# A recommendation tower on one core: vectors kept slot by slot, and a product that reads them with a step of 512 elements

## The chip, the cores and the metric

One core of one Trainium2 chip. The metric is the device time of one execution in microseconds, the median of several. Lower is better.

## The reference

For 512 samples, 26 fields each pick one row of 128 numbers from a table of their own. With a dense vector these make 27 vectors per sample. All pairs of them are multiplied, and a small network of three layers follows:

```python
e = stack([tbl_f[ids[:, f]] for f in range(26)], axis=1)      # 512 x 26 x 128
combined = concatenate([e, dense[:, None, :]], axis=1)        # 512 x 27 x 128
z = einsum('bfd,bgd->bfg', combined, combined)[:, f < g]      # 512 x 351
h = concatenate([z, dense], axis=1)                           # 512 x 479
h = maximum(h @ W_top1 + b_top1, 0)                           # 479 x 512
h = maximum(h @ W_top2 + b_top2, 0)                           # 512 x 256
y = h @ W_top3                                                # 256 x 1
```

## The kernel before

The batch is four tiles of 128 samples. The kernel needs every vector with its 128 numbers down the partitions. It gets them in two ways.

**Look-ups.** Twelve small tables (1000 or 1250 rows) are loaded whole. Their fields are worked in six couples of two. Couples 0 to 2 have 8 chunks of table rows and serve all 512 samples; couples 3 to 5 have 10 chunks and serve samples 128 to 511 only (their first 128 samples are gathered instead). For each couple TensorE spreads the ids over all partitions (`widen`, a product with a one-column selector), ScalarE saves them (`save_wide`, tile `ids_wide`), and VectorE compares them with a row number per chunk (`make_onehot`, ring `onehot` of 7). ScalarE rounds the table to fp32r (`make_high`) and VectorE subtracts to get the rest (`low`, L421). TensorE multiplies `high` and `low` with the one-hot rows (`look_up`, L259: 4 products per chunk), and ScalarE saves the result to `known` (`save_look_up`, L495). VectorE makes three one-hot rows of a couple, then its two `low` tiles, then the other rows; it may run 7 rows ahead of `chunk_done`.

**Gathers.** All other vectors (14 per sample; 20 for the first tile) come by 62 indirect DMAs of GpSimd into `rows`, with samples down the partitions. TensorE transposes them in groups of four or two (`turn_first`, `turn`, L288 and L295) and ScalarE saves them (`save_first`, `save_turn`, L506 and L512).

**Sample order.** `vecs` is one tile of 128 samples x 27 slots, sample by sample. `save_turn` writes its slots into it directly; `place` (L501) copies the looked-up slots and the dense one from `known`, where they lie slot by slot (512 samples each), into `vecs`: it reads them with a step of 512 elements between slots. `gram` (L315) then takes 27 adjacent numbers per partition as both operands of a 27 x 27 product for each sample, four samples side by side in the four column groups of the array.

**The network.** VectorE transposes the products in 32 x 32 blocks (`dots`, L428) and packs the 351 pairs (L444), TensorE transposes them in three chunks (`turn_pairs`, L323), they are copied to `pairs_t` (L452 on VectorE, L526 on ScalarE), and `layer1` (L329), `dense` (L304), `layer2` (L343), `layer3` (L351) follow, with `h1` saved by L455 and L530, `h2` by L517, `y` by L522.

The order on each engine is written out by hand. TensorE works couples 0 to 5 with the first tile's `turn` calls between them and its `gram` in four parts inside couple 4. Then for each tile: `turn_pairs(t)`, `turn(t+1, 0)`, `layer1(t)`, the three other `turn(t+1, u)`, and then `gram(t+1)` in four parts between `layer2(t)` and `dense(t+1)`. `vecs` has one buffer, so ScalarE's `place(t+1)` follows the last `gram(t)`.

Of the kernel before, what the change touches and what calls it, by code (L numbers as in the profile page):

```python
# [43 lines left out]
WIDE = 3  # L44
RING = 7
AHEAD = 3

# [7 lines left out]
JQ = P // 4  # L55
QB = JQ // 2
# [34 lines left out]

def slot(i):
    return i if i < NE else i + 1


def build(nc, ids_gather, ids_onehot, xt, tabs, tables, w1, w2, small, out):
    with ExitStack() as ctx:
# [7 lines left out]
        pick = sb("pick", [NO, NO], F32R)  # L105
        row_ids = sb("row_ids", [P, 2, MAX_CHUNKS])
        ids_rows = sb("ids_rows", [P, NL + TILES * NG], I32)
        ids_in = sb("ids_in", [NO, BATCH], I32)
        ids_flat = sb("ids_flat", [NO, BATCH], F32R)
# [36 lines left out]
        wide_made = sem("wide_made")  # L146
        wide_ready = sem("wide_ready")
        high_ready = sem("high_ready")
        low_ready = sem("low_ready")
        onehot_ready = sem("onehot_ready")  # L150
# [4 lines left out]
        known_placed = sem("known_placed")  # L155
# [13 lines left out]
        h_cols = [slice(n * P, (n + 1) * P) for n in range(4)]  # L169

# [25 lines left out]
        def _(sp):  # L196
# [22 lines left out]
        def _(pool):  # L219
# [8 lines left out]
            def gather(field, at, landed):  # L228
                nc.gpsimd.indirect_dma_start(rows[:, at, :], None, tables[field],  # L229
                                             bass.IndirectOffsetOnAxis(ap=ids_rows[:, at:at + 1], axis=0)  # L230
                                             ).then_inc(landed, 16)

            pool.wait_ge(ids_first_landed, 16)
            for u in range(NFIRST):
                for i in FIRST_GROUPS[u]:
                    gather(LATE_FIELDS[i], i, first_landed[u])
            for t in range(TILES):
                if t == 1:
                    pool.wait_ge(ids_rest_landed, 16)
                for u in range(NGROUPS):  # L240
                    if t > 0:

                        pool.wait_ge(rows_landed[u], t * 16 * len(GROUPS[u]))
                    for i in GROUPS[u]:
                        gather(GATHER_FIELDS[i], NL + t * NG + i, rows_landed[u])

        @block.tensor
        def _(pe):
            def widen(c):
# [3 lines left out]
                for f in range(2):  # L253
                    mm = nc.tensor.matmul(gram_ps[:, f, :], pick[:, 2 * c + f:2 * c + f + 1].to_broadcast([NO, P]),  # L254
# [7 lines left out]
            def look_up(c, between=None):  # L262
# [3 lines left out]
                for k in range(AHEAD):  # L266
                    pe.wait_ge(onehot_ready, CHUNK0[c] + k + 1)
# [3 lines left out]
                for k in range(n):  # L271
                    if k + AHEAD < n:
                        pe.wait_ge(onehot_ready, CHUNK0[c] + k + AHEAD + 1)
# [6 lines left out]
                    if between is not None:  # L280
                        between(k)
# [17 lines left out]
            def rows_at(t, i):  # L299
                return rows[:, NL + t * NG + i, :]  # L300

            def dense(t, ns):
                for n in ns:
                    nc.tensor.matmul(mlp_ps[:, n // N1_DVE, h_cols[n % N1_DVE]], w1_sb[:, PAIR_CHUNKS, n * P:(n + 1) * P],  # L304
                                     known[:, DENSE, bass.ts(t, P)], start=(n % N1_DVE == 0), stop=False,
                                     skip_group_check=True)

            def gram(t, b, part):

                pe.wait_ge(known_placed, t + 1)  # L310
                pe.wait_ge(turn_saved, t * NGROUPS + (NFIRST + NGROUPS))
                for q in range(part * QB // 2, (part + 1) * QB // 2):
                    for j in range(4):
                        v = vecs[:, j * JQ + b * QB + q, :]
                        mm = nc.tensor.matmul(gram_ps[32 * j:32 * j + SLOTS, b, q * SLOTS:(q + 1) * SLOTS],  # L315
                                              v, v, start=True, stop=True)
                if b == 1 and part == 1:
# [7 lines left out]
            def layer1(t):  # L325
                for c in range(PAIR_CHUNKS):
                    pe.wait_ge(pairs_saved[c], t + 1)
                    for n in range(N1):
# [31 lines left out]
            widen(2)  # L360
            turn_first(0)
            look_up(1)
            widen(3)
# [19 lines left out]
            for t in range(TILES - 1):  # L383
                turn_pairs(t)
                turn(t + 1, 0)
                layer1(t)
                for u in range(1, NGROUPS):
                    turn(t + 1, u)
                gram(t + 1, 0, 0)
                layer2(t, range(0, 2))  # L390
                gram(t + 1, 0, 1)
                layer2(t, range(2, N1))
                gram(t + 1, 1, 0)
                dense(t + 1, range(0, 2))
                gram(t + 1, 1, 1)
                dense(t + 1, range(2, N1))
                layer3(t)
            turn_pairs(TILES - 1)
            layer1(TILES - 1)
            layer2(TILES - 1, range(N1))  # L400
            layer3(TILES - 1)

        @block.vector
        def _(dve):
            copy = nc.vector.tensor_copy

            def make_onehot(c, k):
                at = CHUNK0[c] + k
                if at >= RING:
                    dve.wait_ge(chunk_done, at - RING + 1)  # L410
                nc.vector.tensor_scalar(onehot[:, at % RING, :, samples(c)], ids_wide[:, c % WIDE, :, samples(c)],  # L411
                                        row_ids[:, (CHUNKS[c] - 8) // 2, k:k + 1], None, ALU.is_equal
                                        ).then_inc(onehot_ready, 1)

            def make_look_up(c):
                dve.wait_ge(wide_ready, c + 1)
# [6 lines left out]
                for k in range(AHEAD, CHUNKS[c]):  # L423
                    make_onehot(c, k)
# [24 lines left out]
            def save_layer1(t):  # L449
                for c in range(2):  # L450
# [9 lines left out]
            copy(pick[:], ident[0:NO, 0:NO]).then_inc(pick_ready, 1)  # L460
# [14 lines left out]
        def _(act):  # L475
            copy = nc.scalar.copy
            act.dma_start(ids_in[:], ids_onehot).then_inc(ids_in_landed, 16)
            table_dma(act, 1)

            def save_wide(c):  # L480
                act.wait_ge(wide_made, c + 1)
                if c >= WIDE:
                    act.wait_ge(onehot_ready, CHUNK0[c - WIDE + 1])
# [147 lines left out]
```

## Time and profile before

| | |
|---|---|
| time, median of 3 runs | 123.67 us (123.67 to 127.39) |
| the profiled execution | 123.67 us, span 121.8 us |
| granted TensorE clock | 1.000 |
| busy TensorE, weight loads, VectorE, ScalarE, GpSimd | 102.5, 84.3, 64.0, 50.9, 68.4 us |
| read from memory | 13.04 MB |

The span runs from the first to the last instruction; the time of the execution is 1.87 us longer. Busy times overlap, and a TensorE instruction's time includes its latency, so starts of consecutive instructions say more than durations.

### The profile page before, as it was taken

The numbers are of one execution on the slowest core, as the hardware profiler recorded it, in microseconds if no ns is written. First come the engines' busy times: TensorE is split into PE (matmuls) and PEld (weight loads), VectorE is DVE, ScalarE is ACT, GpSimd is POOL, SyncE is SP. The second block draws the span as 40 slices with busy tenths as digits, with TensorE's granted clock in tenths as the row PEclk, the third lists the DMA queues.
The fourth block names the chain that finished last, engine by engine and source line by source line (L and its number), as shares of the span: only waits on it lengthen the run. The fifth ranks groups of instructions, "written<-read, shape, count | busy, mean of one in ns | idle before, by whom it ended". The sixth has DMA issues, their size and how long they took to land.

```text
span 121.8 us, 3449 instructions
## 1 busy us (share of the span) xinstructions
PE 102.5 (84%) x1534; PEld 84.3 (69%) x1534; DVE 64.0 (53%) x122; ACT 50.9 (42%) x66; POOL 68.4 (56%) x70
## 2 busy tenths in 40 slices
PE   0679999999999995999997958999459895994993
PEld 0346868878879973888896948869248593872781
DVE  2299899898799996449990120072000602003421
ACT  4395039159169596000102890229702089020112
POOL 3888887888886877768776767777720000000000
DMA  3999838448447961211121212112120000000000
GB/s 77 330 393 374 328 65 326 158 103 293 159 127 197 368 237 46 70 48 48 43 65 43 67 43 65 54 44 63 43 48 5 5 0 0 5 5 5 0 0 1
DMA packets 4761, 13.27 MB, mean 109 GB/s; under 512 B 1693, under 2 KB 1693, under 8 KB 4746
## 3 DMA queue, kind: packets, MB, share of 16 engines
q1 hardware_dynamic: 2594, 8.43, 20.2%
q0 software_dynamic: 1984, 4.07, 12.1%
q10 hardware_dynamic: 168, 0.55, 1.2%
q8 instruction: 12, 0.20, 0.6%
q14 instruction: 3, 0.02, 0.1%
HBM read 13.04 MB, written 0.00 MB: 107 GB/s over the span
## 4 chain that ended last, share of the span: by engine, by line
PE 63%; ACT 19%; DVE 7%; issue 5%; DMA 4%; SPq 0%; ACTq 0%
PE look_ps L259 17%; PE mlp_ps L259 17%; PE gram_ps L315 10%; ACT vecs L501 7%; PE look_ps L343 7%; ACT vecs L512 6%; DMA table<-tab_dram 4%; ACT high L490 4%; DVE dots L428 3%; PE mlp_ps L304 3%; DVE low L421 2%; PE mlp_ps L329 2%; PE turn_ps L295 2%; PE gram_ps L254 2%; PE gram_ps L323 2%
## 5 line engine op out<-in xcount | busy, mean ns | idle before, releaser
L229 POOL DMA_INDIRECT rows<-tbl_dram,ids_rows x62 | 67.5, 1089 | 19.8 <-issue 18.6
L411 DVE TENSOR_SCALAR onehot<-ids_wide,row_ids 128x768 fp32r<-128x768 f32 (+1 forms) x54 | 35.6, 705 | 9.1 <-PE look_ps L259 5.8
L315 PE MATMUL gram_ps<-vecs 128*27 128x27 f32 x1024 | 13.8, 192 | 7.1 <-issue 3.6
L428 DVE STREAM_TRANSPOSE dots<-gram_ps 128x864 f32<-128x864 f32 x4 | 4.3, 1080 | 28.4 <-PE gram_ps L315 28.4
L315 PEld LDWEIGHTS gram_ps<-vecs 128*27 128x27 f32 x1024 | 11.2, 104 | 10.8 <-issue 9.1
L259 PE MATMUL look_ps<-onehot,high 128*128 128x512 f32 (+1 forms) x52 | 16.8, 427 | 0.8 <-ACT high L490 0.6
L421 DVE TENSOR_TENSOR low<-table,high 128x1024 fp32r<-128x1024 f32 (+1 forms) x12 | 15.7, 1353 | 0.0
L259 PE MATMUL mlp_ps<-onehot,high 128*128 128x384 f32 (+1 forms) x56 | 14.1, 356 | 0.1
L259 PE MATMUL look_ps<-onehot,low 128*128 128x512 f32 (+1 forms) x52 | 13.9, 374 | 0.0
L490 ACT CAST high<-table 128x1024 fp32r<-128x1024 f32 (+1 forms) x12 | 13.4, 1163 | 0.8 <-DMA table<-tab_dram 0.7
L259 PE MATMUL mlp_ps<-onehot,low 128*128 128x384 f32 (+1 forms) x56 | 13.7, 350 | 0.0
L259 PEld LDWEIGHTS look_ps<-onehot,high 128*128 128x128 f32 x52 | 10.0, 208 | 4.3 <-DVE onehot L411 2.4
L329 PE MATMUL mlp_ps<-pairs_t,w_sb 128*128 128x128 f32 x96 | 11.5, 276 | 0.0
L501 ACT COPY vecs<-known 128x1664 f32<-128x1664 f32 (+1 forms) x4 | 11.2, 2804 | 0.0
L495 ACT COPY known<-look_ps 128x1024 f32<-128x1024 f32 (+1 forms) x3 | 2.8, 944 | 19.9 <-PE look_ps L259 19.9
L329 PEld LDWEIGHTS mlp_ps<-pairs_t,w_sb 128*128 128x128 f32 x96 | 11.0, 192 | 0.1
L295 PE MATMUL turn_ps<-ident,rows 128*128 128x128 f32 x56 | 8.4, 278 | 3.0 <-ACT vecs L512 3.0
L259 PEld LDWEIGHTS look_ps<-onehot,low 128*128 128x128 f32 x52 | 9.8, 193 | 1.4
L259 PEld LDWEIGHTS mlp_ps<-onehot,high 128*128 128x128 f32 x56 | 9.9, 188 | 1.1 <-DVE onehot L411 0.5
L259 PEld LDWEIGHTS mlp_ps<-onehot,low 128*128 128x128 f32 x56 | 10.2, 188 | 0.6
L512 ACT COPY vecs<-turn_ps 128x512 f32<-128x512 f32 (+1 forms) x16 | 9.3, 618 | 0.5 <-PE turn_ps L295 0.3
L455 DVE TENSOR_SCALAR h<-mlp_ps,small_sb 128x128 f32<-128x128 f32 x12 | 3.5, 345 | 11.1 <-PE mlp_ps L329 11.1
(36 smaller groups left out, 74.2 us busy)
## 6 DMA issues: line engine op xcount, KB each, us to landing
table<-tab_dram SPq DMA_DIRECT2D x6, 640.0 KB, 5.8
table<-tab_dram SPq DMA_DIRECT2D x5, 512.0 KB, 6.2
rows<-tbl_dram,ids_rows POOLq DMA_INDIRECT x62, 6.0
w_sb<-w_dram SPq DMA_DIRECT2D x1, 768.0 KB, 8.1
table<-tab_dram ACTq DMA_DIRECT2D x1, 512.0 KB, 4.9
w_sb<-w_dram SPq DMA_DIRECT2D x1, 512.0 KB, 9.7
known<-xt_dram SPq DMA_DIRECT2D x1, 256.0 KB, 9.0
w_sb<-w_dram SPq DMA_DIRECT2D x1, 256.0 KB, 6.7
```

The costliest lines, as they stand in the source:

```text
L229: nc.gpsimd.indirect_dma_start(rows[:, at, :], None, tables[field], bass.IndirectOffsetOnAxis(ap=ids_rows[:, at:at + 1], axis=0)).then_inc ...
L259: return nc.tensor.matmul(look_banks(c)[:, f, samples(c)], part(2 * c + f)[:, k, :], onehot[:, (CHUNK0[c] + k) % RING, f, samples(c)], sta ...
L295: mm = nc.tensor.transpose(turn_ps[:, (NFIRST + u) % 2, n * P:(n + 1) * P], rows_at(t, i), ident[:])
L315: mm = nc.tensor.matmul(gram_ps[32 * j:32 * j + SLOTS, b, q * SLOTS:(q + 1) * SLOTS], v, v, start=True, stop=True)
L329: mm = nc.tensor.matmul(mlp_ps[:, n // N1_DVE, h_cols[n % N1_DVE]], w1_sb[:, c, n * P:(n + 1) * P], pairs_t[:, c, :], start=False, stop=(c ...
L343: mm = nc.tensor.matmul(look_ps[:, m, 0:P], w2_sb[:, n, m * P:(m + 1) * P], h1[:, n, :], start=(n == 0), stop=(n == N1 - 1))
L411: nc.vector.tensor_scalar(onehot[:, at % RING, :, samples(c)], ids_wide[:, c % WIDE, :, samples(c)], row_ids[:, (CHUNKS[c] - 8) // 2, k:k ...
L421: nc.vector.tensor_tensor(low_of(i), table_of(i), high_of(i).bitcast(F32), ALU.subtract).then_inc(low_ready, 1)
L428: nc.vector.transpose(dots[:], gram_ps[:, :, 0:QB * SLOTS].rearrange("p h (q g) -> p g h q", g=SLOTS)).then_inc(dots_ready, 1)
L490: copy(high_of(i), table_of(i)).then_inc(high_ready, 1)
L501: return copy(vecs[:, :, slots], known[:, slots, bass.ts(t, P)].rearrange("p s b -> p b s"))
L512: copy(vecs[:, :, KNOWN + g.start:KNOWN + g.stop], spread(turn_ps[:, (NFIRST + u) % 2, :], len(g))).then_inc(turn_saved, 1)
```

## The change

- `known` is gone. `vecs` becomes 27 slots x 512 samples for all tiles. `save_look_up`, `save_first`, `save_turn` and the load of the dense vectors write into it slot by slot; `place` and its semaphore are gone. `gram` reads `vecs[:, :, sample]`: 27 numbers that lie 512 elements (2048 bytes) apart, as both operands. It comes in 8 parts.
- `rows` holds two tiles of gathers. From the third tile on GpSimd waits for the `turn` of two tiles before.
- Ids of couples 2 to 5 are spread by a DMA that reads the same 4 KB for each partition, issued on SyncE's queue between the table loads, and stay int32. `widen` and `save_wide` serve couples 0 and 1 only.
- The last one-hot row of couples 1 to 4 is made by ScalarE in two steps: |id - row| into `gram_ps`, then max(1 - that, 0). VectorE makes the other 50.
- The first tile's `gram` moves from couple 4 to couple 5.
- In the loop over tiles the end of `layer2(t-1)`, `turn(t+1, 0)`, `turn(t+1, 1)` and `layer3(t-1)` stand ahead of `turn_pairs(t)`; `turn(t+1, 2)` and `turn(t+1, 3)` stand inside `layer1(t)`. VectorE saves all three chunks of pairs, in the last tile the third one only and ScalarE the others.

```diff
+HELD_TILES = 2
+SPREAD = 2
+ACT_COUPLES = [1, 2, 3, 4]
+PARTS = 8
...
+def by_act(c, k):
+    return c in ACT_COUPLES and k == CHUNKS[c] - 1
...
+def row_place(t, i):
+    return NL + t % HELD_TILES * NG + i
...
-        rows = sb("rows", [P, NL + TILES * NG, D])
-        known = sb("known", [P, KNOWN, BATCH])
-        vecs = sb("vecs", [P, P, SLOTS])
+        rows = sb("rows", [P, NL + HELD_TILES * NG, D])
+        vecs = sb("vecs", [P, SLOTS, BATCH])
...
+        def wide_of(c):
+            return (ids_wide if c < SPREAD else wide_int)[:, c % WIDE, :, samples(c)]
...
-            sp.dma_start(known[:, DENSE, :], xt).then_inc(x_landed, 16)
+            sp.dma_start(vecs[:, DENSE, :], xt).then_inc(x_landed, 16)
+            def wide_dma(c):
+                if c >= WIDE:
+                    sp.wait_ge(onehot_ready[0], dve_rows(c - WIDE, CHUNKS[c - WIDE] - 1))
+                    if c - WIDE in ACT_COUPLES:
+                        sp.wait_ge(onehot_ready[1], act_rows(c - WIDE))
+                sp.dma_start(wide_int[:, c % WIDE, :, :].rearrange("p f b -> p (f b)"),
+                             ids_onehot[2 * c * BATCH:2 * (c + 1) * BATCH].rearrange("(o n) -> o n", o=1)
+                             .to_broadcast([P, 2 * BATCH])).then_inc(wide_landed[c - SPREAD], 16)
+            wide_dma(2)
             for i in range(HELD, NO):
                 sp.wait_ge(low_ready, i - HELD + 1)
                 table_dma(sp, i)
+                if i in (6, 8, 10):
+                    wide_dma(i // 2)
...
+                    if t >= HELD_TILES:
+                        pool.wait_ge(turned, NFIRST + (t - HELD_TILES) * NGROUPS + u + 1)
                     for i in GROUPS[u]:
-                        gather(GATHER_FIELDS[i], NL + t * NG + i, rows_landed[u])
+                        gather(GATHER_FIELDS[i], NL + t * NG + i, row_place(t, i), rows_landed[u])
...
-            def gram(t, b, part):
-                pe.wait_ge(known_placed, t + 1)
+            def gram(t, part):
                 pe.wait_ge(turn_saved, t * NGROUPS + (NFIRST + NGROUPS))
-                for q in range(part * QB // 2, (part + 1) * QB // 2):
+                pe.wait_ge(look_saved, EARLY_COUPLES if t == 0 else COUPLES)
+                pe.wait_ge(x_landed, 16)
+                for bq in range(part * JQ // PARTS, (part + 1) * JQ // PARTS):
                     for j in range(4):
-                        v = vecs[:, j * JQ + b * QB + q, :]
-                        mm = nc.tensor.matmul(gram_ps[32 * j:32 * j + SLOTS, b, q * SLOTS:(q + 1) * SLOTS],
+                        v = vecs[:, :, t * P + j * JQ + bq]
+                        q = bq % QB
+                        mm = nc.tensor.matmul(gram_ps[32 * j:32 * j + SLOTS, bq // QB, q * SLOTS:(q + 1) * SLOTS],
                                               v, v, start=True, stop=True)
...
             look_up(2)
-            widen(4)
             turn(0, 1)
             look_up(3)
-            widen(5)
             turn(0, 2)
+            look_up(4)
             turn(0, 3)
-            look_up(4, lambda k: gram(0, k // 4, k // 2 % 2) if k % 2 == 0 and k < 8 else None)
-            look_up(5)
+            look_up(5, 0)
...
-            for t in range(TILES - 1):
-                turn_pairs(t)
-                turn(t + 1, 0)
-                layer1(t)
-                for u in range(1, NGROUPS):
-                    turn(t + 1, u)
-                gram(t + 1, 0, 0)
-                layer2(t, range(0, 2))
-                gram(t + 1, 0, 1)
-                layer2(t, range(2, N1))
-                gram(t + 1, 1, 0)
-                dense(t + 1, range(0, 2))
-                gram(t + 1, 1, 1)
-                dense(t + 1, range(2, N1))
-                layer3(t)
...
+            for t in range(TILES):
+                last = t == TILES - 1
+                if t > 0:
+                    layer2(t - 1, range(2 if last else 3, N1))
+                if not last:
+                    turn(t + 1, 0)
+                    turn(t + 1, 1)
+                if t > 0:
+                    layer3(t - 1)
                 turn_pairs(t)
+                if last:
+                    layer1(t)
+                    layer2(t, range(N1))
+                    layer3(t)
+                else:
+                    layer1(t, {1: 2, 2: 3})
+                    gram(t + 1, 0)
+                    layer2(t, [0])
+                    gram(t + 1, 1)
+                    layer2(t, [1])
+                    gram(t + 1, 2)
+                    if t + 1 < TILES - 1:
+                        layer2(t, [2])
+                    gram(t + 1, 3)
+                    for n in range(N1):
+                        pe.wait_ge(h1_saved[0], t * N1_DVE + N1_DVE)
+                        pe.wait_ge(h1_saved[1], t + 1)
+                        dense(t + 1, [n])
+                        gram(t + 1, 4 + n)
...
-            def place(t, slots):
-                return copy(vecs[:, :, slots], known[:, slots, bass.ts(t, P)].rearrange("p s b -> p b s"))
...
-                copy(vecs[:, :, KNOWN + g.start:KNOWN + g.stop], spread(turn_ps[:, (NFIRST + u) % 2, :], len(g))
-                     ).then_inc(turn_saved, 1)
+                copy(vecs[:, KNOWN + g.start:KNOWN + g.stop, bass.ts(t, P)],
+                     by_slot(turn_ps[:, (NFIRST + u) % 2, :], len(g))).then_inc(turn_saved, 1)
...
+            def make_row(c):
...
+                nc.scalar.activation(gram_ps[:, :, samples(c)], wide_of(c), ACT.Abs,
+                                     bias=row_ids_neg[:, (CHUNKS[c] - 8) // 2:(CHUNKS[c] - 8) // 2 + 1]
+                                     ).then_inc(dist_ready, 1)
+                act.wait_ge(dist_ready, act_rows(c))
+                act.wait_ge(chunk_done, at - RING + 1)
+                nc.scalar.activation(onehot[:, at % RING, :, samples(c)], gram_ps[:, :, samples(c)], ACT.Relu,
+                                     bias=1.0, scale=-1.0).then_inc(onehot_ready[1], 1)
```

## Rows read from the trace of the kernel before

**Rows 1.** Busy time of each engine by stage: start and end, then its length.

```profile
core 0: us, PE busy (x) PEld busy (x) DVE busy (x) ACT busy (x) POOL busy (x), PEclk, DMA share, GB/s
...
35.70:42.80 7.10, 7.10 (x42) 6.85 (x42) 7.10 (x12) 5.52 (x6) 5.58 (x6) 1.00 0.85 284
42.80:58.80 16.00, 14.12 (x311) 11.53 (x311) 11.50 (x16) 5.71 (x7) 12.34 (x13) 1.00 0.30 86
58.80:65.00 6.20, 6.18 (x34) 5.83 (x34) 5.42 (x14) 0.00 (x0) 4.67 (x6) 1.00 0.19 52
...
79.20:95.30 16.10, 12.57 (x326) 10.56 (x326) 3.14 (x13) 6.62 (x10) 7.56 (x8) 1.00 0.16 39
```

**Rows 2.** The chain that ended last, second tile's cycle: start, us, what.

```profile
79.19 1.09 DVE dots L428
...
82.64 3.00 ACT vecs L501
...
85.91 1.54 ACT vecs L512 x3
...
89.92 1.30 issue
```

**Rows 3.** TensorE in order of time, couple 4 and two cycles of the loop.

```profile
47.85 0.97 PE L315 MATMUL gram_ps<-vecs 128*27 128x27 f32 x64 [1.48 <-ACT vecs L512]
...
77.09 0.74 PE L315 MATMUL gram_ps<-vecs 128*27 128x27 f32 x64
77.76 0.71 PE L304 MATMUL mlp_ps<-known,w_sb 128*128 128x128 f32 x4
78.40 0.74 PE L315 MATMUL gram_ps<-vecs 128*27 128x27 f32 x64
...
81.34 0.60 PE L295 MATMUL turn_ps<-ident,rows 128*128 128x128 f32 x4
81.77 2.84 PE L329 MATMUL mlp_ps<-pairs_t,w_sb 128*128 128x128 f32 x24
84.45 1.04 PE L295 MATMUL turn_ps<-ident,rows 128*128 128x128 f32 x8
...
88.48 1.16 PE L343 MATMUL look_ps<-h,w_sb 128*128 128x128 f32 x8
89.57 0.34 PE L315 MATMUL gram_ps<-vecs 128*27 128x27 f32 x19
...
113.92 2.94 PE L329 MATMUL mlp_ps<-pairs_t,w_sb 128*128 128x128 f32 x24
```

**Rows 4.** VectorE in order of time, couples 3 to 5 and the packing.

```profile
35.66 6.29 DVE L411 TENSOR_SCALAR onehot<-ids_wide,row_ids 128x768 fp32r<-128x768 f32 x10
41.88 2.93 DVE L421 TENSOR_TENSOR low<-table,high 128x1280 fp32r<-128x1280 f32 x2
...
63.45 0.81 DVE L444 COPY pairs<-dots 128x128 f32<-128x128 f32 x7
```

**Rows 5.** Groups by line and shape: busy us, mean ns, idle before.

```profile
L501 ACT COPY vecs<-known 128x1664 f32<-128x1664 f32 x3 | 9.3, 3111 | 0.0
...
L490 ACT CAST high<-table 128x1280 fp32r<-128x1280 f32 x6 | 7.3, 1276 | 0.0
...
L490 ACT CAST high<-table 128x1024 fp32r<-128x1024 f32 x6 | 6.1, 1049 | 0.8 <-DMA table<-tab_dram 0.7
...
L501 ACT COPY vecs<-known 128x896 f32<-128x896 f32 x1 | 1.9, 1882 | 0.0
...
L495 ACT COPY known<-mlp_ps 128x768 f32<-128x768 f32 x2 | 1.6, 799 | 8.2 <-PE mlp_ps L259 8.2
...
L462 DVE CAST ids_flat<-ids_in 12x512 fp32r<-12x512 int32 x1 | 0.4, 414 | 0.8 <-DMA ids_in<-ids_onehot_dram 0.8
```

**Rows 6.** GpSimd's last gather, and time from issue to landing.

```profile
88.09 0.94 POOL L229 DMA_INDIRECT rows<-tbl_dram,ids_rows  x1 [0.30 <-issue]
...
DMA to landing us min/median/max: 4.9/6.0/6.5
```

More of the change, by code:

```diff
@@ L89, with dve_rows, act_rows @@
 PAIR_CHUNKS = -(-PAIRS // P)
+def by_act(c, k):
+    return c in ACT_COUPLES and k == CHUNKS[c] - 1
+def dve_rows(c, k):
+    return sum(not by_act(a, b) for a in range(c + 1) for b in range(CHUNKS[a] if a < c else k + 1))
+def act_rows(c):
+    return sum(a <= c for a in ACT_COUPLES)
+def row_place(t, i):
+    return NL + t % HELD_TILES * NG + i
 def slot(i):
@@ L146, in build @@
         wide_made = sem("wide_made")
+        wide_landed = [sem(f"wide_landed{c}") for c in range(SPREAD, COUPLES)]
+        neg_ready = sem("neg_ready")
+        dist_ready = sem("dist_ready")
         wide_ready = sem("wide_ready")
@@ L226, in _, with gather @@
                                allow_small_or_imprecise_dtypes=True).then_inc(consts_ready, 1)
-            def gather(field, at, landed):
-                nc.gpsimd.indirect_dma_start(rows[:, at, :], None, tables[field],
+            for i, n in enumerate((8, 10)):
+                nc.gpsimd.iota(row_ids_neg[:, i:i + 1], pattern=[[1, 1]], base=1 - n, channel_multiplier=-n,
+                               allow_small_or_imprecise_dtypes=True).then_inc(neg_ready, 1)
+            def gather(field, at, place, landed):
+                nc.gpsimd.indirect_dma_start(rows[:, place, :], None, tables[field],
                                              bass.IndirectOffsetOnAxis(ap=ids_rows[:, at:at + 1], axis=0)
@@ L279, in look_up @@
                     mm.then_inc(chunk_done, 1)
-                    if between is not None:
-                        between(k)
+                    if gram_tile is not None and k < PARTS:
+                        gram(gram_tile, k)
             def turn_first(u):
@@ L382, in _ @@
             dense(0, range(N1))
[L383 to L401 removed]
+            for t in range(TILES):
[7 more added lines that the diff above has]
+                    layer3(t - 1)
+                turn_pairs(t)
+                if last:
+                    layer1(t)
+                    layer2(t, range(N1))
+                    layer3(t)
+                else:
+                    layer1(t, {1: 2, 2: 3})
[12 more added lines that the diff above has]
+                        gram(t + 1, 4 + n)
         @block.vector
@@ L449, in save_layer1 @@
             def save_layer1(t):
-                for c in range(2):
+                for c in range(PAIR_CHUNKS) if t < TILES - 1 else (2,):
                     dve.wait_ge(pairs_turned, t * PAIR_CHUNKS + (c + 1))
@@ L539, in _ @@
             save_look_up(0)
-            save_wide(2)
+            act.wait_ge(neg_ready, 2)
+            make_row(1)
             make_high(4)
@@ L544, in _ @@
             save_look_up(1)
-            save_wide(3)
+            make_row(2)
             make_high(6)
@@ L567, in _ @@
             for t in range(TILES):
-                save_layer1(t)
+                if t > 0:
+                    save_h2(t - 1, 0)
+                    save_h2(t - 1, 1)
                 if t < TILES - 1:
                     save_turn(t + 1, 0)
-                    if t == 0:
-                        act.wait_ge(look_saved, COUPLES)
-                    place(t + 1, slice(0, KNOWN)).then_inc(known_placed, 1)
-                save_h1(t)
-                if t < TILES - 1:
-                    for u in range(1, NGROUPS):
-                        save_turn(t + 1, u)
-                    save_h2(t, 0)
-                save_h2(t, 1)
-                save_y(t)
+                    save_turn(t + 1, 1)
+                    if t > 0:
+                        save_y(t - 1)
+                    save_turn(t + 1, 2)
+                    save_turn(t + 1, 3)
+                else:
+                    save_y(t - 1)
+                    save_last_layer1()
+                save_h1(t)
+            save_h2(TILES - 1, 1)
+            save_y(TILES - 1)
 def kernel(**inputs):
```

88 lines of the change are left out of this document (50 added, 38 removed).

## The prediction

> **What bounds the kernel now.** I read the page first: TensorE is busy 84% of the span at a granted clock of 1.000, and the chain that ended last is 63% TensorE, 19% ScalarE. Then I cut the span into stages, because the two halves have different limits.
>
> In the look-ups (8 to 65 us) TensorE and VectorE run neck and neck. In couple 3 both are busy in all of the 7.1 us [rows 1]. Couple 4 is another matter: its stage lasts 16.0 us, of which VectorE fills 11.5 and TensorE's own work, read by starts, is 7.1 us of products and 2.6 us of gram. The rest is waiting, for ScalarE's chain of saves ahead of the first gram [rows 3] and then for VectorE. From 65 us on a cycle of one tile repeats. In it TensorE waits in the middle for ScalarE: `place` takes 3.00 us, the saves of three turns 1.54 [rows 2], while `layer1` is done early. One cycle is 16.1 us, the next 16.4 (from the chain's `dots` at 79.19, 95.34 and 111.75). It also holds stalls marked "issue", 1.30 us in one cycle [rows 2] and 1.85 in the next.
>
> **Look-ups.** Removed are four `widen` from TensorE's queue (0.65 us each by the chain; three of them lie ahead of couple 3) and four `save_wide` and the first `place` from ScalarE's. Couple 3 then starts near 33.8 instead of 35.7 and ends near 40.9. From there VectorE sets the time. It makes a one-hot row in 0.62 us and a pair of `low` tiles in 2.9 [rows 4]. A couple of ten rows with one given to ScalarE costs 9 x 0.62 + 2.9 = 8.5 us, against 7.0 for TensorE's products. I put the `low` tiles of couple 3 at 31.2, where the ring lets VectorE begin them, and count on: six rows, three rows of couple 4, `low` until 42.6, six rows, three rows of couple 5, `low` until 51.1, and the next row at 51.7. TensorE has 34 products of couple 5 left then, 5.9 us, and the first tile's gram, 2.6: look-ups end at 60.2, before at 65.0.
>
> ScalarE takes on four one-hot rows in two steps each, about 0.8 us a step (as for a save of 768 elements, 799 ns [rows 5]), 6.4 to 8 us in all, against 4.1 + 1.9 removed. Its second step waits until the couple's third chunk is done, and the next couple's two `high` casts are queued behind it. By my count they end at 40.2 and 48.5, within 0.5 us of when VectorE wants them. I charge nothing; if this cover is gone, it costs up to 1 us per couple. A second activation table would cost 1.3 us once, on an engine with slack there. The DMAs that replace `widen` add 4 x 512 KB. On SyncE's queue each of the last three waits for one-hot rows of three couples back, with the later table loads and the weights queued behind it; every couple's rows are done long before its successors' tables are due, so nothing is added.
>
> The int32 ids are a form that VectorE's one-hot does not have before. The nearest row of int32 input is a cast of 512 elements in 414 ns [rows 5], faster than one element per cycle of the `low` rows (1.13 ns per element: 2.9 us for two of 1280 [rows 4]). I take the price of a float row; at the `low` rate a row of 768 would take 0.87 us, and the 28 rows of couples 3 to 5 would add 7 us.
>
> **The loop.** After the last gram product of a tile TensorE does a quarter of `layer2` (1.09 us for two quarters [rows 3], so 0.55), two turns (0.43 each by starts [rows 3]) and `layer3` (about 0.6 with its wait for `h2`): 2.05 us. `dots` and packing, 1.09 [rows 2] + 0.81 [rows 4], are covered by that; before, they were waited for. Then `turn_pairs` and the first save, 0.65 (three transposes at 0.11, and an estimated equal time for the save). `layer1` is 2.7 by starts [rows 3], with 0.65 of turns inside. The last ScalarE save of a turn falls beside its last third. Then gram 2.6 (0.65 for 64 products [rows 3], four times), three quarters of `layer2` 1.64, and `dense` 1.28 (0.64 per half [rows 3]). The sum is 11.6 us, against 16.1 and 16.4. The cycle becomes TensorE's own work; `place` is gone and the saves are covered.
>
> The first cycle, from 60.2, waits for the last save (0.9), then `dense` 1.2, two turns 0.9, `turn_pairs` and save 0.6 to 0.65, and 9.0 as above: the second tile's gram ends at 72.6 (before 79.2). One more cycle gives 84.2, the last one lacks a quarter of `layer2`: 95.3. The tail was 10.1 us. It now has half a `layer2` and `layer3` ahead of `turn_pairs`, which waits 1 us longer: 11.1. So with gram at its old price and nothing else in the way the span is 106.4.
>
> **The wide step.** This is the large unknown. TensorE's rows of before hold no operand with such a step. Now 64 records take 0.65 us, 10.2 ns each, with 27 columns of weights and 27 moving ones. The one reader of the same data with the same step is `place`, which reads slots 512 elements apart: 3111 ns for 1664 elements, 1882 for 896, so 1.60 ns per element; casts that read neighbours take 1276 for 1280 and 1049 for 1024, 0.89 ns [rows 5]; the two saves of looked-up couples give 0.84. The step costs ScalarE 1.8 to 1.9 times. The bounds for gram are these. Below: nothing, since an f32 column is taken slowly (0.65 us by four groups at once) and each group of columns may hide its reads; a gain is excluded, the products being the same. Above: the four column groups take turns at one element per 1.6 ns, 27 x 1.6 = 43 ns per record, 4.2 times. I take the ratio of the row nearest to it, 1.9. That is 1.24 us for 64 records, +2.35 us per tile.
>
> The Trainium skill (SBUF — State Buffer, in the note on cachelines under Door 1) says that SBUF has lines of 16 bytes and that every access that crosses to a new line pays a penalty; here each of the 27 does. `place` agrees (1.60 against 0.89 ns), and the page gives no price for TensorE. The same note puts a free step at up to four fp32 elements, and this one is 512.
>
> Four tiles at +2.35 give 9.4 (all four gram blocks lie on TensorE's path): 106.4 + 9.4 = 115.8. The profiled execution lies 1.87 above its span and equals the median, 123.67: 117.7. I add 0.8 for hand-overs and stalls of "issue", of which before had 3.5 us and which a slower gram covers: 118.5.
>
> **The rivals.**
> *The step is nearly free for TensorE.* For it: each column group takes two array cycles per column and record, slower than the fp32r products' one. Against: the four groups together already read 27 elements in 10.2 ns, more than any other row shows. The span would be 106.4, but GpSimd's gathers set another bound: the last starts at 88.09 and lands about 6.0 later [rows 6], at 94.1, and the gather order is not sped up. `turn(3, 3)` would be wanted at about 89. Then 0.2, a third of `layer1` 0.9, gram and what is between 5.0, tail 11.1: 111.3, so 113 us. One of the two reads slowed gives 115.
> *The column groups share one read path.* The price is then 3 to 4.2 times, +5.2 to 8.3 us per tile. With 2.6 us of gram per tile the change costs 10.4 us per unit of the factor. The other parts are worth 123.7 - 106.4 - 1.9 - 0.8 = 14.6, so slower than before begins at a factor of 2.4. At 3 it is 130, at 4.2 it is 142. For it: 54 columns from 54 lines per record, in a stage that now reads neighbours. Against: ScalarE's own price for the step is under 2.
> *int32 rows at the slow rate.* 118.5 + 7 = 125.5, and the look-ups would be VectorE's throughout. The cast of ids speaks against it.
>
> **How the numbers follow.** Forecast 0.40 (its own range 115.5 to 123, factors 1.7 to 2.4); nearly free 0.27; shared path 0.28; int32 0.05. A measurement of this kernel can tell about 2% from no change, that is 121.2 to 126.1. Faster: all of the second case and somewhat over half of the first, 0.53. Same: the upper part of the first, the int32 case, the lower edge of the shared path, 0.17. Slower: 0.30. The range runs from 111 (nearly free, stalls gone, gathers a little earlier) to 137 (factor 3.7), which leaves out some 0.15 of chance, nearly all above.
>
> **What would show it.** Starts of gram blocks: 32 records in 0.33 us (free), 0.62 (forecast), over 1.0 (shared). No idle between `layer1` and gram. One-hot rows of 768 at 0.62. The end of couple 5 near 62.5, cycles near 14. If `turn(3, 2)` and `turn(3, 3)` wait for a DMA, gathers bound the end. The prediction fails by the factor first; then by VectorE's row from int32; then if ScalarE's two-step rows hold up the `high` casts.

## The result, and the profile after

| | median | runs |
|---|---|---|
| before | 124.39 us | 10 (122.91 to 127.39) |
| changed | 132.07 us | 10 (131.05 to 132.78) |

The ratio is 1.069, 95% interval 1.064 to 1.074: the change makes the kernel slower by 7%. The profiled execution has a span of 130.3 us at a granted clock of 1.000. Some executions, of the kernel before above all, run slower at a lower granted clock; ratios and their intervals, here and below, leave those out, so they are not the quotients of the medians.

First TensorE's rows. These are the changed kernel in order of time: start, length, what, and in brackets idle time before it. The first three are in couple 5, the others in the second cycle of the loop; they answer to [rows 3]. A record is one TensorE instruction as the trace lists it; each f32 product stands there as two, so a tile's gram of 128 samples is 256 records.

```profile
52.60 0.51 PE L309 MATMUL mlp_ps<-onehot,low 128*128 128x384 f32 x2
53.04 1.02 PE L373 MATMUL gram_ps<-vecs 128*27 128x27 f32 x32
53.99 0.62 PE L309 MATMUL mlp_ps<-onehot,high 128*128 128x384 f32 x2
...
85.67 0.71 PE L403 MATMUL look_ps<-h,w_sb 128*128 128x128 f32 x4
...
99.05 0.49 PE L360 MATMUL mlp_ps<-vecs,w_sb 128*128 128x128 f32 x2
99.47 1.02 PE L373 MATMUL gram_ps<-vecs 128*27 128x27 f32 x32
100.41 0.49 PE L360 MATMUL mlp_ps<-vecs,w_sb 128*128 128x128 f32 x2
...
103.12 0.71 PE L403 MATMUL look_ps<-h,w_sb 128*128 128x128 f32 x4
```

From the start of a gram block to the start of what follows, 99.47 to 100.41, are 0.94 us for 32 records. Before, 64 records in the loop took 0.64 to 0.67. So the product costs 29 ns per record in place of 10, 2.9 times, and I had put it at 1.9. A cycle, from 85.67 to 103.12, is 17.45 us, against 16.15 and 16.4 before and 13.95 in the forecast.

Next the stages, as in [rows 1]: couple 3, couple 4, couple 5, and the second cycle.

```profile
33.50:41.50 8.00, 7.71 (x47) 7.33 (x46) 7.86 (x11) 5.46 (x7) 6.17 (x7) 1.00 0.92 291
41.50:49.80 8.30, 7.49 (x45) 7.11 (x44) 8.16 (x12) 5.10 (x6) 6.47 (x7) 1.00 0.32 99
49.80:67.60 17.80, 16.74 (x299) 13.74 (x297) 8.43 (x10) 1.07 (x2) 14.45 (x12) 1.00 0.16 41
85.70:103.10 17.40, 17.24 (x329) 15.21 (x325) 4.10 (x14) 3.85 (x8) 4.73 (x5) 1.00 0.10 25
```

Couple 4, which no longer holds the first gram, fell from 16.0 us to 8.3, with VectorE busy in 8.16 of it: up to here the forecast stands. Couple 5 grew from 6.2 to 17.8: it now holds the slow gram, 7.5 us of it, waits 1.04 us for a one-hot row, and its own products are slower between the small blocks. In the loop TensorE is busy in 17.24 of 17.40 us; ScalarE is busy in 3.85 and no longer bounds anything.

Last, VectorE in order of time, answering to [rows 4], and the two saves of `h1` by group (busy us, mean ns).

```profile
34.47 5.78 DVE L478 TENSOR_SCALAR onehot<-ids_wide,row_ids 128x768 fp32r<-128x768 int32 x9
40.16 2.89 DVE L491 TENSOR_TENSOR low<-table,high 128x1280 fp32r<-128x1280 f32 x2
...
51.48 4.78 DVE L478 TENSOR_SCALAR onehot<-ids_wide,row_ids 128x768 fp32r<-128x768 int32 x6
56.85 1.20 DVE L478 TENSOR_SCALAR onehot<-ids_wide,row_ids 128x768 fp32r<-128x768 int32 x1 [0.59 <-PE mlp_ps L309]
```

```profile
L526 DVE TENSOR_SCALAR h<-mlp_ps,small_sb 128x128 f32<-128x128 f32 x12 | 5.4, 655 | 11.8 <-PE mlp_ps L389 11.8
...
L614 ACT ACTIVATE h<-mlp_ps,small_sb 128x128 f32<-128x128 f32 x4 | 3.5, 864 | 4.4 <-PE mlp_ps L389 4.4
```

Nine rows of int32 ids in 5.78 us are 0.64 each: the slow rate feared for them did not come. But a row made beside the wide gram took 1.20 us instead of 0.62, and the saves of `h1` 655 and 864 ns instead of 345 and 370. The means include the last tile, whose saves have no gram beside them (0.37 us on ScalarE); the three others took 1.00 to 1.05. The first two experiments show that it is the step of gram's reads that slows these engines.

### The profile page after: what moved, and what is told of

Read it like the earlier page. It is cut to its first block, busy times and chain, and to the rows that moved or that the text cites. A ratio compares the mean times of both kernels' runs of the same rounds, so it can differ in the third digit from the quotient of the medians.

```text
span 130.3 us, 3474 instructions
## 1 busy us (share of the span) xinstructions
PE 118.3 (91%) x1526; PEld 101.0 (77%) x1526; DVE 66.0 (51%) x120; ACT 44.2 (34%) x64; POOL 71.6 (55%) x72
## 4 chain that ended last, share of the span: by engine, by line
PE 79%; DVE 10%; DMA 4%; ACT 3%; issue 1%; SPq 0%
PE gram_ps L373 23%; PE mlp_ps L309 15%; PE look_ps L309 14%; PE mlp_ps L389 9%; PE look_ps L403 7%; DVE low L491 6%; PE mlp_ps L360 5%; DMA table<-tab_dram 4%; PE turn_ps L351 4%; DVE onehot L478 3%; PE look_ps L411 2%; ACT high L559 2%; DVE pairs_t L523 1%; ACT vecs L564 1%; PE gram_ps L381 1%
## 5 line engine op out<-in xcount | busy, mean ns | idle before, releaser
L276 POOL DMA_INDIRECT rows<-tbl_dram,ids_rows x62 | 70.5, 1137 | 19.5 <-issue 18.6
L478 DVE TENSOR_SCALAR onehot<-ids_wide,row_ids 128x768 fp32r<-128x768 int32 (+2 forms) x50 | 34.8, 759 | 4.9 <-ACT ids_wide L553 2.5
L373 PEld LDWEIGHTS gram_ps<-vecs 128*27 128x27 f32 x1024 | 28.7, 222 | 4.8 <-issue 2.0
L373 PE MATMUL gram_ps<-vecs 128*27 128x27 f32 x1024 | 32.2, 286 | 0.0
L309 PE MATMUL mlp_ps<-onehot,high 128*128 128x384 f32 (+1 forms) x56 | 15.2, 372 | 1.3 <-DVE onehot L478 1.3
L309 PEld LDWEIGHTS look_ps<-onehot,high 128*128 128x128 f32 x52 | 10.2, 208 | 5.8 <-DVE onehot L478 3.9
L583 ACT ACTIVATE h<-look_ps,small_sb 128x128 f32<-128x128 f32 x7 | 2.2, 365 | 33.2 <-PE look_ps L403 33.2
L389 PE MATMUL mlp_ps<-pairs_t,w_sb 128*128 128x128 f32 x96 | 12.8, 279 | 0.6 <-DVE pairs_t L523 0.5
L526 DVE TENSOR_SCALAR h<-mlp_ps,small_sb 128x128 f32<-128x128 f32 x12 | 5.4, 655 | 11.8 <-PE mlp_ps L389 11.8
L403 PE MATMUL look_ps<-h,w_sb 128*128 128x128 f32 x64 | 10.3, 294 | 0.2 <-DVE h L526 0.2
L564 ACT COPY vecs<-mlp_ps 128x768 f32<-128x768 f32 (+1 forms) x3 | 2.6, 873 | 18.4 <-PE mlp_ps L309 18.2
```

The lines of the kernel that those rows point to most:

```text
L276: nc.gpsimd.indirect_dma_start(rows[:, place, :], None, tables[field], bass.IndirectOffsetOnAxis(ap=ids_rows[:, at:at + 1], axis=0)).then_ ...
L309: return nc.tensor.matmul(look_banks(c)[:, f, samples(c)], part(2 * c + f)[:, k, :], onehot[:, (CHUNK0[c] + k) % RING, f, samples(c)], sta ...
L373: mm = nc.tensor.matmul(gram_ps[32 * j:32 * j + SLOTS, bq // QB, q * SLOTS:(q + 1) * SLOTS], v, v, start=True, stop=True)
L389: mm = nc.tensor.matmul(mlp_ps[:, n // N1_DVE, h_cols[n % N1_DVE]], w1_sb[:, c, n * P:(n + 1) * P], pairs_t[:, c, :], start=False, stop=(c ...
L403: mm = nc.tensor.matmul(look_ps[:, m, 0:P], w2_sb[:, n, m * P:(m + 1) * P], h1[:, n, :], start=(n == 0), stop=(n == N1 - 1))
L526: nc.vector.tensor_scalar(h1[:, n, :], mlp_ps[:, 0, h_cols[n]], b1_sb[:, n:n + 1], 0.0, ALU.add, ALU.max).then_inc(h1_saved[0], 1)
```

## The experiments

All times below are of the profiled execution's rows unless a median is named; "per 32 records" is from a block's start to the next instruction's start, 0.07 to 0.08 us less than the length its row shows.

**1. Neighbours.** Only the address is changed. This kernel leaves out the real pairs: it multiplies other numbers, as many of them and in the same order.

```diff
+            flat = vecs[:].rearrange("p s b -> p (s b)")
...
+            def at(t, j, bq):
+                return (j * JQ + bq) * SLOTS
...
-                        v = vecs[:, :, t * P + j * JQ + bq]
+                        v = flat[:, at(t, j, bq):at(t, j, bq) + SLOTS]
```

> The changed kernel with one thing undone: each gram product reads 27 numbers that lie next to each other (wrong numbers; everything else, the number of products and their order too, stays). Theory A (the wide step is the whole loss): 32 records of gram fall from 0.94 us to 0.33, and the time from 132 to 108 to 114 us, with turn(3, 2) and turn(3, 3) waiting for gathers. Theory B (the new order and its eight small parts cost as well): the blocks stay above 0.5 us, or the time stays above 120 us. Saves of h1 beside gram, 1.0 us on ScalarE in the changed kernel, return to 0.37 if the wide reads slow them, and stay at 1.0 if any gram beside them does.

Measured: median 114.76 us (113.49 to 115.77), ratio to before 0.913 (0.905 to 0.922). TensorE in the second cycle of this kernel:

```profile
77.41 0.71 PE L408 MATMUL look_ps<-h,w_sb 128*128 128x128 f32 x4
...
86.68 0.42 PE L378 MATMUL gram_ps<-vecs 128*27 128x27 f32 x32
87.03 0.49 PE L360 MATMUL mlp_ps<-vecs,w_sb 128*128 128x128 f32 x2
87.45 0.42 PE L378 MATMUL gram_ps<-vecs 128*27 128x27 f32 x32
...
90.10 0.71 PE L408 MATMUL look_ps<-h,w_sb 128*128 128x128 f32 x4
```

A block takes 0.35 us (86.68 to 87.03), and the kernel is 17.3 us faster than the changed one. The address alone is worth that, more than the whole loss of 7.7. Everything else in the change gains 9%. Theory A has the price of the blocks right, but its time was 108 to 114 us: the eight small parts cost something too, as theory B had it, and a cycle is 12.7 us (77.41 to 90.10) where the forecast had 11.6. The turns of tile 3 did not wait for gathers either. The last gather began at 87.14 and landed about 4.3 us later (the median of this kernel, 6.0 in [rows 6]), and `turn(3, 2)` came at 93.85 where I had wanted it near 89. The saves of `h1` are back at 345 and 368 ns, so it was the wide reads that slowed them and not gram as such.

**2. Sixteen bytes more.** Slots 516 elements apart in place of 512; the kernel computes the whole model.

```diff
-        vecs = sb("vecs", [P, SLOTS, BATCH])
+        vecs = sb("vecs", [P, SLOTS, BATCH + PAD])        # PAD = 4
```

> The changed kernel with slots 516 elements apart in place of 512 (2064 bytes), results as the reference's. Theory A (every column is a new line of memory, wherever it lies): no change, 0.94 us per 32 records, 131 to 133 us. Theory C (a step of 2048 bytes meets one bank again and again): blocks fall to between 0.33 and 0.6 us and the time to 110 to 121 us.

Measured: median 120.33 us (119.74 to 120.76), ratio 0.964 (0.957 to 0.971). Its gram blocks, and the same saves:

```profile
72.45 0.71 PE L404 MATMUL look_ps<-h,w_sb 128*128 128x128 f32 x4
73.09 0.65 PE L374 MATMUL gram_ps<-vecs 128*27 128x27 f32 x32
73.68 0.71 PE L404 MATMUL look_ps<-h,w_sb 128*128 128x128 f32 x4
```

```profile
L527 DVE TENSOR_SCALAR h<-mlp_ps,small_sb 128x128 f32<-128x128 f32 x12 | 3.5, 346 | 11.8 <-PE mlp_ps L390 11.8
...
L615 ACT ACTIVATE h<-mlp_ps,small_sb 128x128 f32<-128x128 f32 x4 | 1.5, 367 | 4.4 <-PE mlp_ps L390 4.4
```

A step of 2064 bytes costs 0.58 us per 32 records, one of 2048 bytes 0.94. Theory A as I had written it here, that only the new line counts, falls, and block and time lie within what theory C had. Of the extra of 0.59 us, 0.36 went with the four elements; 0.23 stayed. With four more elements per slot the change is 11.7 us faster and beats the kernel before. The other engines are not slowed either.

**3 and 4. Fifteen other steps.** Parts of gram in tiles 1 to 3 read with a step of their own, in two kernels that leave out the real pairs, with one execution each.

```diff
+STEPS = [1, 2, 3, 4, 8, 32, 129, 512]      # second kernel: [5, 16, 33, 48, 64, 256, 520, 144]
-                        v = vecs[:, :, t * P + j * JQ + bq]
+                        v = read(BATCH if t == 0 else STEPS[part], ...)
```

> The changed kernel, where the eight parts of gram of tiles 1 to 3 read with steps of 1, 2, 3, 4, 8, 32, 129 and 512 elements (wrong numbers; the first tile as it was). Theory A (lines): 0.33 us at step 1, then rising with the lines that 27 numbers touch (8, 14, 21, 27 lines at steps 1 to 4), 0.94 from step 4 on and no more after it. Theory C (banks): 0.33 us up to 8, and much only at steps that are multiples of a power of two, so 129 is fast and 32 and 512 slow.

> As the kernel with eight steps (wrong numbers), now with steps of 5, 16, 33, 48, 64, 256, 520 and 144 elements. Lines alone: all at 0.58 us per 32 records, as steps 4, 8 and 129 were. Banks chosen by low address bits above the line: 5, 33 and 520 (8 elements beyond 512) at 0.58, 64 and 256 at 0.94 as 32 and 512 were; 16, 48 and 144 between (0.6 to 0.9) if they visit two banks and 32 visits one.

Measured, tile 1 of the first kernel, parts 0 to 6, then the second kernel's parts 0, 1, 3, 4 and 6:

```profile
74.73 0.42 PE L377 MATMUL gram_ps<-vecs 128*27 128x27 f32 x32
75.72 0.43 PE L377 MATMUL gram_ps<-vecs 128*27 128x27 f32 x32
76.73 0.55 PE L377 MATMUL gram_ps<-vecs 128*27 128x27 f32 x32
77.84 0.64 PE L377 MATMUL gram_ps<-vecs 128*27 128x27 f32 x32
78.83 0.68 PE L377 MATMUL gram_ps<-vecs 128*27 128x27 f32 x32
79.86 1.03 PE L377 MATMUL gram_ps<-vecs 128*27 128x27 f32 x32
81.24 0.65 PE L377 MATMUL gram_ps<-vecs 128*27 128x27 f32 x32
```

```profile
74.93 0.65 PE L377 MATMUL gram_ps<-vecs 128*27 128x27 f32 x32
76.15 0.77 PE L377 MATMUL gram_ps<-vecs 128*27 128x27 f32 x32
...
78.73 0.76 PE L377 MATMUL gram_ps<-vecs 128*27 128x27 f32 x32
79.84 1.02 PE L377 MATMUL gram_ps<-vecs 128*27 128x27 f32 x32
...
82.57 0.66 PE L377 MATMUL gram_ps<-vecs 128*27 128x27 f32 x32
```

| step in elements | us per 32 records |
|---|---|
| 1, 2 | 0.35, 0.36 |
| 3 | 0.47 |
| 4, 5, 33, 129, 516, 520 | 0.56 to 0.60 |
| 8 | 0.61 |
| 16, 48, 144 (odd multiples of 16) | 0.69 to 0.70 |
| 32, 64, 256, 512 | 0.94 to 0.96 |

Two things add up. The cost grows from step 2 to step 4, where each number lies in 16 bytes of its own, and then stays. On top of that comes a price for steps that are multiples of 16 elements, and the full one for multiples of 32: 128 bytes. A step of 32 elements is as bad as one of 512, and 520 is as good as 4. That is what a choice of bank by the address within 128 bytes would give: the second kernel's expectation named it, put 5, 33 and 520 at 0.58, 64 and 256 at 0.94 and the three others between, and all eight came out so. The banks themselves no run shows, only the pattern of prices. The Trainium skill (SBUF — State Buffer, the note on cachelines under Door 1) has the first part, lines of 16 bytes, and asks for two reads per line, which the trace bears out (0.35 and 0.36 us at steps 1 and 2); it also calls a step of four fp32 elements free, and here that costs 0.57 against 0.35.

**5 and 6. Which operand, how many groups.** Eight kinds of reads in the eight parts, once with 512 and once with 516; these kernels too leave out the real pairs and have one execution each.

```diff
+READS = [(1, 1, 4), (512, 1, 4), (1, 512, 4), (512, 512, 4), (1, 1, 1), (512, 512, 1), (512, 512, 2), (1, 1, 2)]
+                        w_step, m_step, groups = ... READS[part]      # weights, moving, column groups
+                        g = j % groups
+                        mm = nc.tensor.matmul(gram_ps[32 * g:32 * g + SLOTS, ...], w, v, ...)
```

> The changed kernel, where the parts of gram of tiles 1 to 3 read: 0 both operands neighbours; 1 weights wide; 2 moving wide; 3 both wide; 4 neighbours in one column group; 5 wide in one group; 6 wide in two groups; 7 neighbours in two groups (wrong numbers). Theory D (one shared read path for both operands and all groups): part 1 and part 2 each cost about half of the extra, 0.6 to 0.65 us against 0.94 in part 3, and part 6 stays near 0.94. Theory E (weights and moving numbers have a path each, used at once): each alone costs the whole 0.94. Theory F (only one of the two pays): one of them stays at 0.33. If each group has a path of its own, part 6 takes twice part 3 and part 5 four times, as neighbours would too.

> The eight kinds of reads again, wide now 516 elements in place of 512 (wrong numbers). At 512 they took per 32 records: neighbours 0.35, weights wide 0.64, moving wide 0.62, both 0.94, one group 0.99 and 1.99 wide, two groups 1.11 wide and 0.56. If the line alone costs a fixed time in each stream, one group wide falls to 1.3 to 2.0 and four groups stay at 0.58; if the doubling in one group was the bank, one group wide falls back to 0.99 and only the four groups together show a price.

Measured, tile 1 of the kernel with 512, in the order of READS:

```profile
73.40 0.42 PE L380 MATMUL gram_ps<-vecs 128*27 128x27 f32 x32
74.39 0.71 PE L380 MATMUL gram_ps<-vecs 128*27 128x27 f32 x32
75.67 0.69 PE L380 MATMUL gram_ps<-vecs 128*27 128x27 f32 x32
76.93 1.01 PE L380 MATMUL gram_ps<-vecs 128*27 128x27 f32 x32
...
78.29 1.06 PE L380 MATMUL gram_ps<-vecs 128*27 128x27 f32 x32
...
79.70 2.06 PE L380 MATMUL gram_ps<-vecs 128*27 128x27 f32 x32
...
82.11 1.18 PE L380 MATMUL gram_ps<-vecs 128*27 128x27 f32 x32
...
83.64 0.63 PE L380 MATMUL gram_ps<-vecs 128*27 128x27 f32 x32
```

| us per 32 records | 512 | 516 |
|---|---|---|
| neighbours, four groups | 0.35 | 0.35 |
| weights wide, four groups | 0.64 | 0.55 |
| moving wide, four groups | 0.62 | 0.53 |
| both wide, four groups | 0.94 | 0.57 |
| both wide, two groups | 1.11 | 0.97 |
| both wide, one group | 1.99 | 1.77 |
| neighbours, two groups, one group | 0.56, 0.99 | 0.56, 0.99 |

This names the error of the forecast. With one group the wide step costs 1.99 / 0.99 = 2.0 times and with two 1.11 / 0.56 = 2.0, close to what it costs `place` on ScalarE. With four groups it is 0.94 / 0.35 = 2.7: with neighbours four groups take a third less than two, with the wide step only 15% less. At 512 each operand alone adds 0.27 to 0.29 us and both together 0.59: they add up, as if they shared what is short (theory D, though it had the two groups near 0.94 and they took 1.11). At 516 they do not add up, 0.55 and 0.53 alone and 0.57 together (theory E). With both, 32 x 54 columns in 0.94 us are 0.54 ns per column read. The near doubling in one group remains at 516 (1.77 / 0.99), so little of it is the distance of 512. That the line makes it is likely by experiment 3; short steps in one group were not run.

**7. The step alone, in the kernel before.** Its order, its ids, its one-hot rows; the layout is new, with what follows from it: no `place`, and `rows` for two tiles.

```diff
-        known = sb("known", [P, KNOWN, BATCH])
-        vecs = sb("vecs", [P, P, SLOTS])
+        vecs = sb("vecs", [P, SLOTS, BATCH])
-                    place(t + 1, slice(0, KNOWN)).then_inc(known_placed, 1)
-                        v = vecs[:, j * JQ + b * QB + q, :]
+                        v = vecs[:, :, t * P + j * JQ + b * QB + q]
```

> The kernel before with this one part of the change alone: vecs slot by slot with 512 elements between slots, no place, rows for two tiles; its order and everything else as before. If the price of the step is the same here, 64 records of gram take 1.88 us in place of 0.65, which adds 4 x 4.9 = 19.7 us; place leaves the chain but the turns stay behind layer1, which saves some 1.6 us in each of three cycles, the stalls of issue (3.5 us) are covered, and couple 4 may lose its wait for the first place: 129 to 136 us, slower than before by more than the whole change. If the small parts of the new order are what makes wide reads slow, the blocks stay near 1.2 us and the time at 118 to 125 us.

Measured: median 133.5 us (133.04 to 135.66), ratio 1.076 (1.063 to 1.089). 64 records took 1.72 us (its rows at 79.31 and 81.03), where the expectation had 1.88. The time is within the forecast of 129 to 136; the small parts of the new order are not what makes wide reads slow, though they add to it: 64 records in one block cost 0.16 us less than two blocks of 32, and 27 ns per record is 2.6 times the 10.2 of before. The changed kernel shows the same where its last tile has 64 records in one block (1.72 us from 112.59). The layout makes the kernel before slower by 8%.

**8. Sample order, `place` hidden.** The changed kernel with `known` and two buffers of `vecs` in sample order.

```diff
+        known = sb("known", [P, KNOWN, BATCH])
+        vecs = sb("vecs", [P, 2, P, SLOTS])
...
                 save_h1(t)
+                if t + 2 < TILES:
+                    act.wait_ge(gram_done, t + 1)
+                    place(t + 2, slice(0, KNOWN))
```

> The changed kernel with sample order brought back: known, vecs of two buffers in sample order, and place done where ScalarE has nothing to do (tile 0 in couple 4, tile 1 after couple 4 and the last two slots after couple 5, tiles 2 and 3 beside the gram before); results as the reference's. If the new order alone is the gain, it equals the kernel that reads neighbours: 112 to 116 us, 0.33 to 0.35 us per 32 records. If place costs even when hidden, by delaying ScalarE's high casts or the saves of turns, 117 us or more.

Measured: median 115.38 us (114.07 to 115.94), ratio 0.927 (0.905 to 0.950); it computes the whole model. Within the noise it equals the kernel of neighbours, and its second cycle has the same length, 12.69 us (76.26 to 88.95), so no cost of `place` shows. ScalarE in its first cycle:

```profile
69.92 0.37 ACT L620 ACTIVATE h<-mlp_ps,small_sb 128x128 f32<-128x128 f32 x1 [0.42 <-PE mlp_ps L391]
70.19 3.12 ACT L572 COPY vecs<-known 128x1664 f32<-128x1664 f32 x1
76.78 0.63 ACT L589 ACTIVATE h<-look_ps,small_sb 128x128 f32<-128x128 f32 x2 [3.47 <-PE look_ps L405]
```

The 3.12 us lie where ScalarE waits 3.47 us more for `layer2`. In the new order a second buffer is all that `place` needed; the wide step was bought to remove work that this order hides. Whether a second buffer does as much in the order of before was not run.

**9 to 11. Larger blocks.** Kernel 8 with gram in four blocks of 64 in the loop; then also in couple 5, with two chunks of pairs of the last tile transposed ahead of `layer3`; and kernel 2 (516) with four blocks everywhere.

```diff
                     gram(t + 1, 0)
-                    layer2(t, [0])
                     gram(t + 1, 1)
-                    layer2(t, [1])
+                    layer2(t, [0, 1])
                     gram(t + 1, 2)
+                    gram(t + 1, 3)
...
```

> The kernel with hidden place, and gram in four blocks of 64 records between halves of layer2 and dense, in place of eight of 32. Each change from small to large products cost 0.05 to 0.1 us in the changed kernel (a dense step 0.42 us where two together took 0.64), so some 0.8 us per tile less in TensorE's queue: 110 to 114 us. If fetching the instructions bounds gram, stalls of issue of 1 to 2 us come back in longer blocks, as before, and the time is 114 us or more.

> The kernel with hidden place and four blocks of gram, with the first tile's gram in couple 5 in four blocks too (after chunks 1, 3, 5 and 7), and in the last tile two chunks of pairs transposed ahead of layer3; results as the reference's. If each change between small and large products costs 0.1 us, couple 5 ends 0.8 us sooner, and the tail is 0.5 us shorter: 111.5 to 113 us against 113.5. If instruction fetch takes it back in stalls of issue, 113.5 or more.

> The kernel with slots 516 elements apart, and gram in four blocks everywhere (after chunks 1, 3, 5 and 7 in couple 5); results as the reference's, still without place. If the changes between small and large products cost 0.1 us each, 3 to 4 us less than with eight parts: 116.5 to 118 us against 120.3. If at 516 the products themselves set the time and the rest hides, 119 us or more.

Measured: 113.52 us (112.69 to 114.07), ratio 0.915 (0.901 to 0.928); 114.4 (112.8 to 115.61), 0.922 (0.910 to 0.933); and with 516, 115.88 (115.37 to 116.33), 0.942 (0.935 to 0.949). For the two with `place` the intervals overlap each other and that of kernel 8, so no gain from larger blocks is shown in the time. The first two cycles of kernel 9 are 1.1 us shorter than those of kernel 8 (63.13 to 87.21, 63.76 to 88.95). But in its last tile TensorE stands still after gram:

```profile
97.87 0.74 PE L375 MATMUL gram_ps<-vecs 128*27 128x27 f32 x64
100.29 1.98 PE L405 MATMUL look_ps<-h,w_sb 128*128 128x128 f32 x8 [1.68 <-issue]
```

After this stall the granted clock is 0.54 from 100.3 to 104.0, near its lower level of 1.2 GHz: the eight products of `layer2` take 1.98 us, which took 1.16 in kernel 8, and the time from there to the end is 11.7 us, against 10.5 in kernel 8. Kernel 8 also stalls near there, for 1.06 us, and its clock stays at 1.00. Kernel 10 stalls for 2.02 us and runs the following products at 0.50 to 0.83. So the stall costs twice, and with it the gain is given back. 113.52 is still within the first branch of kernel 9's expectation (110 to 114); the 114.4 of kernel 10 is in the second. Whether the stalls are the fetching of instructions was not tested.

At 516, where such a stall was 0.38 us and the clock stayed at 1.000, the larger blocks do pay: 4.5 us between the medians (120.33 to 115.88), 2.2% between the ratios, whose intervals do not touch. Of the 5.3 us between the two traces, 4.3 lie in couple 5 and the three cycles, against 3 to 4 forecast; the other 0.9 is an earlier start of couple 5's products, which the blocks do not explain. The rows show why it pays here: at 516, 64 records in one block take 1.02 us (69.77 to 70.79) and two blocks of 32 take 1.16; with neighbours it is 0.67 and 0.70. Kernels 8 to 10 have the lowest medians of those that compute the whole model, 7 to 9% below the kernel before; kernel 11, at 6%, is not shown to be slower than 8, nor 10 to be better.

## Why the prediction was wrong

The range held the time, but only because it was drawn wide for the rival of a shared read path; the forecast of 118.5 and its direction were wrong, and 0.30 had been given to slower. By the rivals' own chances that should have been 0.28 at most, since the int32 case was counted as the same.

- *What bounds the kernel before, and that the new order gains*: right in kind, too large in size. With neighbours the same order gives a ratio of 0.913, 9.9 us by the medians of 114.76 and 124.69, where the sum had 14.6. In couple 4 of before, gram was also 3.6 us by starts (0.90 for 64 records, from 47.85), not 2.6.
- *Look-ups*: the marks held. Couple 3 began at 33.55 (forecast 33.8), VectorE's row that sets couple 5 at 51.48 (51.7), ScalarE's `high` casts were in time, int32 rows took 0.64.
- *The wide step, "I take the ratio of the row nearest to it, 1.9"*: this is the step that failed. The row was right for a single reader, which kernels 5 and 6 repeat on TensorE (2.0). It does not hold for four column groups that are read at once. The price was 2.9 times that of before: 0.94 us per 32 records, where the forecast's 1.9 times gave 0.62. A tile's gram takes 7.55 us where I had 2.6 + 2.35 = 4.95: four tiles, 10.4 us. The rival "the column groups share one read path" had the place right, and its turning point of 2.4 too; its worst case of 4.2 was too dear. I also did not ask whether 512 itself matters: 516 would have been 0.58, under my 0.62.
- *The cycle of 11.6 us without the step*: mis-sized. With neighbours it was 12.7 (77.41 to 90.10, and the same in the kernel of experiment 8). I took products in blocks of before; in eight small parts a step of `dense` takes 0.42 us, not 0.32, and one of `layer2` 0.64, not 0.55. In couple 5 four products took 0.91 us between blocks, not 0.70. In the changed kernel, its gram taken out, couple 5 is 2.0 us longer than forecast and begins 0.4 later, and the three cycles are 0.7, 0.9 and 0.6 longer: 4.6 in all. The tail came out at 10.55, 0.6 shorter than forecast. The changes between small and large products are the likely cause, since the rows around them grow. With half as many changes the cycles were shorter at both steps (experiments 9 and 11), but the time fell only at 516.
- *Gathers bound the end if the step is free*: wrong, as told under experiment 1.

10.4 and 4.6, less 0.6, are 14.4 us, within rounding the difference between the span of 130.3 and the 115.8 of the forecast's sum.

## What to carry to other kernels

A price per element from one reader on another engine is no price for TensorE with several column groups at work: ask how many streams read at once. When an operand must be read with a large step, pad the step so that it is no multiple of 16 elements (f32); it is one constant, and here it turned 7% slower into 4% faster. The steps measured were f32 reads of 27 numbers. Before removing a copy from the path, look whether a second buffer and a place in the order where its engine waits hide it.

## What the runs showed of the hardware that was not expected

A step that is a multiple of 32 elements (128 bytes) costs TensorE 0.94 to 0.96 us per 32 records and the steps of 4 elements or more that were run and are no multiple of 16 (4, 5, 8, 33, 129, 516, 520) 0.56 to 0.61, with neighbours at 0.35. While TensorE reads with the step of 512, instructions of other engines take longer too: saves of `h1` took 655 and 864 ns on average and a one-hot row 1.20 us, and 346, 367 and 0.62 at a step of 516. Which part of those instructions waits, their reads or their writes, was not tested. A stall of 1.68 us on TensorE was followed by 3.7 us at a granted clock of 0.54, one of 1.06 us by none.
